# Soft mixture of experts: experts and combination in one block, slot norms one round ahead; attention padding written by ScalarE

### What does this kernel compute?

```python
logits = (jnp.einsum('tzd,ed->tze', x, phi_w) + phi_b).reshape(t, z, n, p)   # n = 64, p = 32
D = jax.nn.softmax(logits, axis=3)
C = jax.nn.softmax(logits, axis=2)
X_tilde = jnp.einsum('tznp,tzd->npd', D, x)
X_tilde = jnp.clip(X_tilde, -33000.0, 65000.0)
X_tilde = tanh(layer_norm(X_tilde))
Y_tilde = jnp.einsum('npd,ndH->npH', X_tilde, expert_w) + expert_b[:, None, :]
Y = jnp.einsum('tznp,npH->tzH', C, Y_tilde)
...
x = x + jnp.tanh(g_xattn[i]) * attention_i(layernorm(x), ctx)   # i = 0..3, 8, 8, 16 and 16 heads
x = x + jnp.tanh(g_ffn[i]) * ffn_i(layernorm(x))
```

### What does the change do?

The experts' weights get a buffer of the whole mixture (it also serves as the raw phi while the logit block starts), and their first four loads are issued in the middle of the logit block. Clip and norm of the first two expert rounds are done inside that block's second half, the others one or two rounds ahead. The norms of the batches are made a round before they are needed, and ScalarE makes the rounded copy XH that VectorE made. The expert rounds open the combination block, whose logit loads and first maxima lie between them; the maximum over the experts is one reduction in place of six folds. In all attentions ScalarE copies padding from a small tile.

```diff
 # wide attentions (l0x, l1x)
-            nc.gpsimd.memset(KLO[:, :, :, :].bitcast(F32), 0.0).then_inc(s_pch, 1)
-            nc.gpsimd.memset(QB[:, :, :, :].bitcast(F32), 0.0).then_inc(s_zero, 1)
-            pool.wait_ge(s_pch, 1)
+            nc.gpsimd.memset(pads[:, :], 0.0).then_inc(s_pch, 1)
             for e in range(2):
                 row = HALF - HALF * e
-                nc.gpsimd.memset(KLO[row:row + 1, :, e, :].bitcast(F32), 1.0).then_inc(s_zero, 1)
+                nc.gpsimd.memset(pads[row:row + 1, e:e + 1], 1.0).then_inc(s_pch, 1)
...
         def _(act):
+            act.wait_ge(s_pch, 3)
+            for e in range(2):
+                nc.scalar.copy(KLO[:, :, e, :], pads[:, e:e + 1].unsqueeze(2).to_broadcast([P, SLOTS, KS])).then_inc(s_zero, 1)
+            nc.scalar.copy(QB[:, :, :, :].rearrange("p n e s -> p (n e) s"),
+                           pads[:, 2:3].unsqueeze(2).to_broadcast([P, 2 * SLOTS, S])).then_inc(s_zero, 1)
 # narrow attentions (l2x, l3x)
             nc.gpsimd.memset(negm[:, :, :, :], 0.0).then_inc(s_set2, 1)
-            nc.gpsimd.memset(KD[:, :, :].bitcast(F32), 0.0).then_inc(s_pch, 1)
-            pool.wait_ge(s_pch, 1)
-            pool.wait_ge(s_set, 1)
-            nc.gpsimd.tensor_scalar(KD[:, :, :], KD[:, :, :].bitcast(F32), unit[:, :], unit[:, :], ALU.mult, ALU.add)\
-                .then_inc(s_set2, 1)
-            nc.gpsimd.memset(QD[:, :, :].bitcast(F32), 0.0).then_inc(s_set2, 1)
+            pool.wait_ge(s_xn, 1)
+            for slot in range(3):
+                nc.gpsimd.memset(QD[:, slot * NS:(slot + 1) * NS, :].bitcast(F32), 0.0).then_inc(s_set2, 1)
...
         def _(act):
+            act.wait_ge(s_set, 1)
+            for slot in range(3):
+                nc.scalar.copy(KD[:, slot * NS:(slot + 1) * NS, :],
+                               unit[:, :].unsqueeze(2).to_broadcast([P, NS, S])).then_inc(s_kpad, 1)
 # soft mixture, logit block: loads by sync, norms and copies
+                    if n == TILES:
+                        sp.wait_ge(s_lo, DC)
+                        for slot in range(T):
+                            load_experts(sp, 0, slot)
                     sp.wait_ge(s_lr, n + 1)
...
-                    dve.wait_ge(s_tf, rnd * DC + c + 1)
+                    dve.wait_ge(s_th, rnd * DC + c + 1)
                     xh, xl = XH[:, rnd % 2, c, :], XL[:, rnd % 2, c, :]
-                    ch.link(nc.vector.tensor_copy(xh, tbank[:, :]))
...
+                pieces = {}
+                for b in range(1, B):
+                    todo = pieces_of(b) + [lambda: dve.sem_inc(s_xn, 1)]
+                    for i, piece in enumerate(todo):
+                        pieces.setdefault(min(i // 2, 2) if b == 1 else (b - 2) * TILES + 3 + i, []).append(piece)
+                pieces[B * TILES + 3] = [lambda: dve.wait_ge(s_out, 4)]
+                for i in range(2):
+                    for j, piece in enumerate(slot_norm(ch, i, lambda t, i=i: XZ[:, i, t, :])):
+                        pieces.setdefault(B * TILES + 4 + 2 * (7 * i + j), []).append(piece)
...
-                    for piece in pieces[2 * k:2 * k + 2]:
+                    for piece in pieces.pop(n, []):
                         piece()
-                    if pieces and k == 2:
-                        dve.sem_inc(s_xn, 1)
 # combination block, which the experts now open
-            LOADS = 4
+            LOADS, EARLY = 3, 2
...
+                for i in range(1, TURNS):
+                    for t in range(T):
+                        sp.wait_ge(dbanks.filled, (i - 1) * (DC + T) + DC + t + 1)
+                        load_experts(sp, i, t)
+                    load_logits(i - 1)
+                for n in range(TURNS - 1, N):
+                    load_logits(n)
...
                 def weights(n):
-                    fold(m[:, n % 2, :], LG[:, n % LOADS, :], ALU.max)
+                    ch.link(nc.vector.tensor_reduce(m[:, n % 2, :], LG[:, n % LOADS, :].rearrange("p (n q) -> p q n", q=NP),
+                                                    AX.X, ALU.max))
...
+                for i in range(TURNS):
+                    dbanks.start(i)
+                    for c in range(DC):
+                        nc.vector.tensor_copy(ZT[:, c, :], dbanks.to_empty(dve)[:, :]).then_inc(dbanks.emptied, 1)
+                    if i + 2 < TURNS:
+                        for piece in slot_norm(ch, i + 2, lambda t: slots_of(i + 2)[:, t, :]):
+                            piece()
+                        dve.sem_inc(s_xz, 1)
+                    else:
+                        weights(i - 2)
+                    dve.wait_ge(s_eb[i % 2], 16 * EC * (i // 2 + 1))
+                    for t in range(T):
+                        nc.vector.tensor_tensor(XS[:, i * T + t, :], dbanks.to_empty(dve)[:, 0:HO], EB[:, i % 2, t, :],
+                                                ALU.add).then_inc(dbanks.emptied, 1)
+                    dbanks.end()
+                total(0)
+                for n in range(EARLY, N + 3):
...
```

More of the change, by code:

```diff
@@ L323, in wide_attention_stage @@
         XN, CN = sb("XN", [P, T, D]), sb("CN", [P, T, D])
+        pads = sb("pads", [P, 3])
         KHI, KLO = sb("KHI", [P, SLOTS, 2, KS], F32R), sb("KLO", [P, SLOTS, 2, KS], F32R)
@@ L385, in _ @@
         def _(pool):
-            nc.gpsimd.memset(KLO[:, :, :, :].bitcast(F32), 0.0).then_inc(s_pch, 1)
-            nc.gpsimd.memset(QB[:, :, :, :].bitcast(F32), 0.0).then_inc(s_zero, 1)
-            pool.wait_ge(s_pch, 1)
+            nc.gpsimd.memset(pads[:, :], 0.0).then_inc(s_pch, 1)
             for e in range(2):
                 row = HALF - HALF * e
-                pool.wait_ge(s_zero, 1 + e)
-                nc.gpsimd.memset(KLO[row:row + 1, :, e, :].bitcast(F32), 1.0).then_inc(s_zero, 1)
+                pool.wait_ge(s_pch, 1 + e)
+                nc.gpsimd.memset(pads[row:row + 1, e:e + 1], 1.0).then_inc(s_pch, 1)
             pool.wait_ge(s_zero, 3)
@@ L559, in _ @@
         def _(act):
+            act.wait_ge(s_pch, 3)
[3 more added lines that the diff above has]
+                           pads[:, 2:3].unsqueeze(2).to_broadcast([P, 2 * SLOTS, S])).then_inc(s_zero, 1)
+            act.wait_ge(s_zero, 3)
             if norm_ctx:
                 act.wait_ge(s_w, W_ALL)
-            act.wait_ge(s_zero, 1)
             act.wait_ge(s_scale, 1)
@@ L967, in narrow_attention_stage @@
         s_raw, s_scale, s_set, s_set2 = sem("raw"), sem("scaled"), sem("setup"), sem("setup_pool")
+        s_kpad = sem("key_padding")
         s_xn, s_hi = sem("xn"), sem("columns_hi")
@@ L1036, in _ @@
                     if step[1] == 0:
-                        sp.wait_ge(s_set2, 3)
+                        sp.wait_ge(s_set2, 4)
+                        sp.wait_ge(s_kpad, 3)
                     sp.wait_ge(s_scr, 32 * (b + 1))
@@ L1066, in _ @@
                     .then_inc(s_pch, 1)
-                pool.wait_ge(s_pch, 2)
+                pool.wait_ge(s_pch, 1)
             for step in order:
@@ L1168, in _ @@
                         if n == 0:
-                            pe.wait_ge(s_set2, 4)
+                            pe.wait_ge(s_set2, 5)
                         if n % 2 == 0:
@@ L1197, in _ @@
                             pe.wait_ge(s_dg, 8 * n + 8)
-                            pe.wait_ge(s_set2, 5)
+                            pe.wait_ge(s_set2, 6)
                     A.wait_room(pe, ("st", n, 2 * p + 1))
@@ L1270, in _ @@
                     if b == 0 and t == 0:
-                        act.wait_ge(s_set2, 4)
+                        act.wait_ge(s_set2, 5)
                     A.wait_filled(act, step)
@@ L2133, in keep, with load_experts, clipped, slot_norm @@
             return outer.enter_context(nc.sbuf_tensor("l1f_" + name, shape, dt))
+        def load_experts(sp, i, t):
+            sp.dma_start(EW[:, t, :, :], ew_rows[:, (i * T + t) * EC * DC:(i * T + t + 1) * EC * DC, :]).then_inc(s_ew[t], 16)
+        def clipped(ch, i):
+            for t in range(T):
+                ch.step(nc.vector.tensor_scalar(XS[:, i * T + t, :], XS[:, i * T + t, :], -33000.0, 65000.0, ALU.max, ALU.min))
+            ch.settle()
+        def slot_norm(ch, i, dst):
+            return [lambda: clipped(ch, i)] + layer_norm_pieces(nc, ch, lambda t: XS[:, i * T + t, :], dst, st)
         XS = keep("XS", [P, SC, D])
+        EW = keep("EW", [P, T, EC * DC, HO])
+        XZ = keep("XZ", [P, 2, T, D])
         st = statistics(nc, g, outer, "l1f_")
+        s_ew = [g.semaphore(f"l1f_experts{t}") for t in range(T)]
+        TURNS = SC // T
+        ew_rows = dr["L1_expert_w"].rearrange("n (c p) h -> p (n c) h", p=P)
         stored = nc.dram_tensor("l1f_logits", [B * T, P, SL], F32, kind="Internal").ap()
@@ L2152, in soft_moe_stage @@
             NG = QW // NP
-            phi, phi_h, phi_l = sb("phi", [P, DC, SL]), sb("phi_h", [P, DC, SL], F32R), sb("phi_l", [P, DC, SL], F32R)
+            phi = [EW[:, c, :, :].rearrange("p a h -> p (a h)") for c in range(DC)]
```

(108 more changed lines are left out.)

### What did one profiled run look like?

How to read it: one execution, slowest core, us unless ns; L and a number is a source line. 1 busy time by engine, 2 the same in 40 slices (tenths; PEclk the granted TensorE clock), 3 DMA queues, 4 the chain that set the end, 5 groups by cost and what they waited for, 6 DMA issues and landing times. The chain is left out here.

```text
span 6139.7 us, 67726 instructions
## 1 busy us (share of the span) xinstructions
PE 5197.4 (85%) x24307; PEld 3082.3 (50%) x24466; DVE 4052.5 (66%) x7089; ACT 2541.7 (41%) x4370; POOL 1340.8 (22%) x795
## 2 busy tenths in 40 slices
PE   5888888897788887897677699999799959999798
PEld 2343333443344445676566334343688824333687
DVE  5666666654566666776899555554676666665787
ACT  3554554552455552232233255545444424455222
POOL 1434344440133332232233100000000022222000
PEclk8999999999999998898788699999899979999899
DMA  1000000000000001114321232321100042341000
GB/s 52 4 4 4 4 4 4 1 1 5 25 4 8 7 1 52 57 74 137 132 78 48 62 72 42 73 39 35 47 1 1 1 83 53 66 76 35 27 1 28
DMA packets 144385, 221.98 MB, mean 36 GB/s; under 512 B 21410, under 2 KB 78196, under 8 KB 139700
## 3 DMA queue, kind: packets, MB, share of 16 engines
q1 hardware_dynamic: 144052, 217.65, 14.0%
HBM read 146.28 MB, written 71.30 MB: 35 GB/s over the span
## 5 line engine op out<-in xcount | busy, mean ns | idle before, releaser
L416 POOL TENSOR_TENSOR l0x_SU<-l0x_SU,l0x_PT 128x1024 f32<-128x1024 f32 x192 | 463.0, 2411 | 344.0 <-ACT l0x_PT L632 343.0
L1423 DVE TENSOR_REDUCE l2x_negm<-l2x_d 128x2 bf16<-128x1024 f32 x256 | 315.0, 1231 | 251.5 <-PE l2x_d L1178 245.1
L1423 DVE TENSOR_REDUCE l3x_negm<-l3x_d 128x2 bf16<-128x1024 f32 x256 | 311.6, 1229 | 169.7 <-PE l3x_d L1175 165.8
L632 ACT ACTIVATE l0x_PT<-l0x_a 128x512 f32<-128x512 f32 x512 | 279.8, 595 | 346.4 <-PE l0x_a L522 343.6
L1291 ACT ACTIVATE l2x_PT<-l2x_a 128x512 f32<-128x512 f32 x512 | 278.0, 595 | 300.5 <-PE l2x_a L1206 251.7
L799 DVE TENSOR_REDUCE l0x_mpart<-l0x_d 128x2 f32<-128x1024 f32 x256 | 305.9, 1218 | 144.9 <-PE l0x_d L492 141.2
L1291 ACT ACTIVATE l3x_PT<-l3x_a 128x512 f32<-128x512 f32 x512 | 278.0, 595 | 229.6 <-PE l3x_a L1206 144.3
L533 PE MATMUL l0x_o<-l0x_PT,l0x_V 128*64 128x512 f32 x1024 | 297.6, 661 | 8.5 <-ACT l0x_OS L638 8.4
L521 PE MATMUL l0x_a<-l0x_QA,l0x_KHI 128*128 128x512 f32 x512 | 243.5, 476 | 63.8 <-ACT l0x_PT L632 63.8
L2589 PE MATMUL l1c_o<-l1f_XS,l1c_CT 128*128 128x256 f32 x1024 | 272.1, 419 | 6.2 <-ACT l1c_CT L2556 6.2
L1088 POOL TENSOR_TENSOR l3x_DG<-ident_b,l3x_negm 128x256 bf16<-128x256 bf16 x256 | 157.1, 619 | 531.1 <-DVE l3x_negm L1423 280.7
(11 more groups left out here) (543 smaller groups left out, 13234.3 us busy)
## 6 DMA issues: line engine op xcount, KB each, us to landing
l1f_logits<-l1a_LR SPq DMA_DIRECT2D x128, 256.0 KB, 2.4
l1c_LG<-l1f_logits SPq DMA_DIRECT2D x32, 1024.0 KB, 4.8
l1b_EW<-in_L_expert_w SPq DMA_DIRECT2D x16, 1024.0 KB, 9.1
l2x_scr<-l2x_KN SPq DMA_DIRECT2D x16, 1024.0 KB, 4.3
l3x_scr<-l3x_KN SPq DMA_DIRECT2D x16, 1024.0 KB, 4.3
l2x_KD<-l2x_scr SPq DMA_DIRECT2D x96, 128.0 KB, 6.5
l2x_QD<-l2x_scr SPq DMA_DIRECT2D x96, 128.0 KB, 9.1
l3x_KD<-l3x_scr SPq DMA_DIRECT2D x96, 128.0 KB, 5.9
```

Source lines behind the costliest of these rows:

```text
L416: nc.gpsimd.tensor_tensor(total, so_far, PT[:, i % NPAIR, :, :], ALU.add).then_inc(s_su, 1)
L632: nc.scalar.activation(PT[:, i % NPAIR, e, :], A.slot(fill)[:, :], ACT.Exp).then_inc(A.emptied, 1)
L1423: nc.vector.tensor_reduce(dst[:, 2 * h:2 * h + 2, 0], out[:, :, :], AX.X, ALU.max, negate=True)\
```

### What were the times without the change?

| what | value |
| --- | --- |
| median of 3 runs | 6138.71 us |
| the profiled execution's own time | 6141.79 us |
| its span | 6139.7 us |
| PE, DVE, ACT, POOL busy | 85%, 66%, 41%, 22% |
| mean granted clock of TensorE | 0.93 |
| logit block l1a, first to last logit | 2356 to 2865 us |
| expert block l1b | 2870 to 2945 us |
| combination l1c | 2948 to 3395 us |

### What was expected?

Each stretch has its own limit: VectorE with GpSimd in the combination, waits for norms in the logit block, transfers in the experts' stretch. 75 + 50 + 28 + 28 = 181 us off 6138.7 gives 5957 us, range 5905 to 6010.

### Faster or slower?

Faster: a run takes 3.1% less time than it did.

The changed kernel takes 5954.45 us (median of 4 runs, 5942.05 to 5958.71) against 6142.24 us for the kernel before on the same chip: ratio 0.9689, 95% interval 0.9667 to 0.9712 (this and every ratio below is that of the means; the times are medians). The profiled execution took 5955.91 us, its span is 5954.1 us against 6139.7, 185.6 us less. TensorE is busy 5190.8 us (5197.4 before), at a granted clock of 0.942 (0.932). The two busy times are not quite comparable: with 24466 weight loads in each trace, the one before holds records of only 24307 matmuls, the one after of all 24466.

What follows compares the result with a forecast made beforehand.

Steps and rivals of the forecast that it cites:

- The combination, forecast 75 us: Combination block: one reduction under GpSimd's product takes about 2.9 us off each block of tokens, some 30 times; 75 us counted.
- the discount from 85 to 75 us for TensorE: Combination block: TensorE, at 78%, may become the limit near 10.3 us a block, so 75 us counted, not 85.
- The logit block, forecast 50 us: Logit block's first stretch: norms a round ahead and VectorE relieved of a copy bring nearly the later pace; 50 us.
- The experts' stretch, forecast 28 us: Last dispatch to combination's first turned weights, 98 us: remaining bytes about 60 us plus 10 us of filling; 28 us gained.
- The openings, forecast 28 us: Four attentions' openings: GpSimd's fills delay a tiny norm operation (10.5 us), ScalarE is idle; 28 us, later query fills counted against.
- The way to the other side: Combination: strided reduction at three times 2.29 us or more loses the gain; with held stores about 6160 us; slower 0.02.

### Why was the prediction right, and which steps missed?

The forecast was 181 us off and 5957 us; measured were 5954.45 us, and 185.6 us less in the trace. That the two lie so close is in part luck: the three stretches of the mixture and the three openings that gained come to 203.5 us in the trace, and 17.9 us went elsewhere, most of it in the second and third attentions, whose lengths scatter from execution to execution. The largest single cause is one statement: the maximum over the experts as one reduction in place of six folds of halves. The reduction fits beside GpSimd's product, where the first fold lasted 5.44 us and ended behind it. Put alone into the kernel before, it took the combination from 423.7 to 335.4 us and the kernel from 6149.22 to 6053.57 us.

- **The combination, forecast 75 us, measured 88.4.** The mechanism was right: 2.9 us of each block of tokens were to leave the loop, 13.57 us became 10.6. The step that missed is the discount from 85 to 75 us for TensorE, which I expected to become the limit near 10.3 us a block because it was busy 78% of the time. It had no term behind it: 78% of 13.57 us is 10.6, not 10.3, and either lies below the 10.7 us that the loop was to keep. The share was also taken at the mean granted clock of 0.88, without allowing for it. With shorter waits the clock came out at 0.99 to 1.00, and 258.9 of 300 us were busy in the kernel with the reduction alone: TensorE did not bind. The low mean clock was a result of the slow loop, as the one changed statement removed it. One size was off without effect: the reduction was taken as 2.29 us from a contiguous one, and the strided one takes 3.73, still under the product's 4.54.
- **Why a reduction escapes.** Beside GpSimd's running product a fold with two inputs in SBUF took 5.44 us, where 1.2 was its length alone; the reduction took 3.73 beside the product and 3.66 in the experts' rounds, where GpSimd is idle. The Trainium skill, "SBUF — State Buffer", section "Who interferes with whom", says that on trn2 `tensor_reduce` never contends with GpSimd for the shared port pair, and that an instruction with two SBUF inputs does against a GpSimd instruction that reads SBUF; this trace agrees with both. Part of the order is the kernel's own: VectorE's next subtraction of the maximum has to wait for the product in any case, as it writes the buffer that the product reads. So the reduction can give no more than its place under the product.
- **The logit block, forecast 50 us, measured 51.0.** I expected nearly the pace of the block's second half once the norms came a round ahead and VectorE lost a copy. The norms' schedule is the cause: with it put back alone the block took 514.3 us in place of 462.1, and TensorE waited 48.3 us for norms in place of 7.4. The move of the copy to ScalarE gives 9 us, and only once the norms are ahead (471.1 us with the copy on VectorE again).
- **The experts' stretch, forecast 28 us, measured 30.8, for partly the wrong reason.** I put the stretch down to bytes and gave a quarter of them, loaded early, a share of the gain. Without the early loads the stretch was 4.7 us longer, and the transfers went faster, 313 GB/s in place of 286. The sum, 15.6 MB at the old 245 GB/s and 10 us of filling, came near by two errors against each other: at 286 GB/s over 69.9 us about 20 MB moved. By TensorE's waits the gain is norms and tanh made ahead (40.5 to 2.7 us) and the combination's first weights readied between the rounds (25.8 to 8.8 us), less 11.8 us of new waits for the experts' weights; no run separates the two.
- **The openings, forecast 28 us, measured about 23** (the kernel with GpSimd's fills put back in all four attentions: ratio 0.9727 against 0.9689, with intervals that just overlap). The fills held up small operations of the norm, as forecast: one took 10.49 us beside them and 0.17 without. The first attention gave 8.7 us, the third 10.2 and the fourth 14.4 up to the first norm, 33 together. The second attention, which the forecast had among the gains, was 14.6 us longer in this execution at a clock of 0.96 instead of 0.98; with its fills alone put back the kernel took 5953.93 us, no different, so its opening is not shown to matter.
- **The way to the other side**, a reduction three times as slow from its stride, did not come: it took 3.73 us against 2.29, 1.6 times. Nor did stores held up behind the expert loads: the logit block took 461.0 us without the early loads and 462.1 with them.

### What carries over to other kernels?

Where VectorE and GpSimd take turns in a loop, put beside GpSimd's long operation the VectorE operation that does not wait for it, here a reduction with one input, and the rest outside: it may be slower by itself than what it replaces, as long as it ends first. Read TensorE's busy share at a low granted clock as an upper bound of its need: here a tighter loop brought the clock from 0.88 to 1.00, and the same matmuls took 291.8 us in place of 336.1. When bytes seem to pace a stretch, check the waits of each round first: a load made early gave little here (4.7 us for a quarter of the weights), where the queue could still go faster.

### What did the runs show of the hardware that was not expected?

- **A reduction with a stride of 128 bytes took 1.6 times as long.** 2048 elements took 2.29 us contiguous (to 4 results, in the third attention's opening) and 3.56 to 3.76 us with elements 128 bytes apart (to 32 results), with or without GpSimd beside it. The number of results explains little of it: contiguous reductions of 512 elements to 16 results took 0.68 us in the logit block, which with the 2.29 us leaves at most 0.007 us for a result, and by this estimate at most 0.2 of the 1.4 us for the 28 more. The Trainium skill, "SBUF — State Buffer", section "Door 1: The DMA port swizzle", says that each access that crosses to a new 16-byte line pays a penalty; the trace agrees, and 1.6 times is what it came to here.
- **A waiting VectorE operation can be passed over.** In the third attention's opening an operation on 128x4 elements lasted 10.49 us: it started inside one GpSimd operation of 5.46 us and ended only behind the next one of 5.22 us, which began at once after the first. With GpSimd's fills put back into the changed kernel it lasted 10.49 us again.
- **Identical work scattered by 15 us, with the granted clock.** The second attention has the same TensorE instructions in all eight traced kernels, and took 713.4 to 728.1 us; its TensorE busy time went from 607 to 624 us, and its idle time stayed near 105. The three kernels with all old openings had 713.4 to 713.5 us, the others 715.9 to 728.1. What in the rhythm of the work decides it was not found.
